# Down phase of a fused attention and feed-forward kernel: another order of the work on four engines

### Which function is being tuned?

```python
xn = _layernorm(x)
x = x + attention(xn, ln_g, ln_b, w_qkv, w_out) + ffn(xn, w_gate, w_up, w_down)

# attention: windows of 128 rows; each looks at itself and both neighbours, 8 heads of 64
qk, v = split(layernorm(xn) * ln_g + ln_b) @ w_qkv.T      # queries and keys are one projection
sim  = einsum(rotate(bq), rotate(bk));  attn = softmax(mask(sim))
out  = einsum(attn, bv) @ w_out.T

# ffn: weights rounded to -1, 0, 1 times a scale, rows of activations rounded to 8 bits
gate = silu(bitlinear(x, w_gate)); up = bitlinear(x, w_up)       # 1024 -> 4096
return bitlinear(gate * up, w_down)                              # 4096 -> 1024
```

### What does the change do?

- TensorE: the values of heads 0 to 3 move ahead of the first half of the qkv projection, from step to step between runs of the down projection; heads 4 to 7 follow it, and in both down functions all values now come before the last `add_attention`. Runs are cut at other places; no run is added or dropped.
- SyncE: the transposes of exponentials 0 to 3 go ahead of `turn_xq`; pieces 0 and 1 go behind the last exponential; piece 2 goes behind the second half of attention.
- ScalarE: pieces are decoded later among the exponentials, and the next input one chunk earlier.
- VectorE: maxima of the scores, bank reads and piece quantisation take another order (the read "P5" comes ahead of the maximum of head 4, the chunk maximum and the scales); `moments` and `variance` move to the gate phase; normalisation and the keys' rotation come one chunk earlier.

```diff
@@ -551,29 +551,28 @@
                     load_x(t + 2)
+                for h in range(4):
+                    turn_exp(tp, h)
                 if t < NT - 1:
                     turn_xq(t + 1)
-                for h in range(5):
+                for h in range(4, 7):
                     turn_exp(tp, h)
-                if t < NT:
-                    turn_piece(t, 0)
-                turn_exp(tp, 5)
-                if t < NT:
-                    turn_piece(t, 1)
-                turn_exp(tp, 6)
-                turn_exp(tp, 7)
                 if t > 4 and t % 2 == 0:
...
                     load_pair_residual(NT - 1)
+                turn_exp(tp, 7)
+                if t < NT:
+                    turn_piece(t, 0)
+                    turn_piece(t, 1)
                 turn_attn(tp, 0)
...
                     store_quarter(t - 2, "Z", 1, 1)
+                turn_attn(tp, 1)
                 if t < NT:
                     turn_piece(t, 2)
-                turn_attn(tp, 1)
                 if t == 4:
...
@@ -860,28 +859,28 @@
                 scores(tp, 6)
-                run(1, rest16["a"], rest_r, 8, 16)
+                run(1, rest16["a"], rest_r, 8, 12)
                 scores(tp, 7)
+                values(tp, 0)
+                run(1, rest16["a"], rest_r, 12, 16)
+                values(tp, 1)
                 e.wait_ge(Vr, read(p, "P6"))
                 run(0, piece(p, "a0"), t3, 0, 8, stop=True).then_inc(Td, 1)
+                values(tp, 2)
                 add_attention(1, a, 1).then_inc(Td, 1)
+                values(tp, 3)
                 if t + 1 < NT:
                     project(t + 1, 0)
-                values(tp, 0)
+                values(tp, 4)
                 e.wait_ge(Vr, read(p, "P7"))
                 run(0, piece(p, "a1"), t4, 0, 8).then_inc(Td, 1)
-                values(tp, 1)
+                values(tp, 5)
                 run(0, rest16["a"], rest_l, 0, 4)
-                values(tp, 2)
-                run(0, rest16["a"], rest_l, 4, 8)
-                values(tp, 3)
-                run(0, rest16["a"], rest_l, 8, 12)
-                values(tp, 4)
-                run(0, rest16["a"], rest_l, 12, 16)
-                values(tp, 5)
+                values(tp, 6)
+                run(0, rest16["a"], rest_l, 4, 10)
+                values(tp, 7)
+                run(0, rest16["a"], rest_l, 10, 16)
                 add_attention(0, a, 0).then_inc(Td, 1)
-                values(tp, 6)
-                values(tp, 7)
                 if t + 1 < NT:
...
@@ -904,24 +903,25 @@
                 scores(tp, 6)
-                run(0, rest16["b"], rest_r, 0, 8)
+                values(tp, 0)
+                run(0, rest16["b"], rest_r, 0, 6)
                 scores(tp, 7)
-                run(0, rest16["b"], rest_r, 8, 16)
+                values(tp, 1)
+                run(0, rest16["b"], rest_r, 6, 11)
+                values(tp, 2)
+                run(0, rest16["b"], rest_r, 11, 16)
+                values(tp, 3)
                 add_attention(0, b, 1).then_inc(Td, 1)
...
                     project(t + 1, 0)
-                values(tp, 0)
+                values(tp, 4)
                 run(1, rest16["b"], rest_l, 4, 8)
-                values(tp, 1)
-                values(tp, 2)
+                values(tp, 5)
                 run(1, rest16["b"], rest_l, 8, 12)
-                values(tp, 3)
-                values(tp, 4)
+                values(tp, 6)
                 run(1, rest16["b"], rest_l, 12, 16)
-                values(tp, 5)
+                values(tp, 7)
                 add_attention(1, b, 0).then_inc(Td, 1)
-                values(tp, 6)
-                values(tp, 7)
                 if t + 1 < NT:
...
@@ -1221,17 +1221,16 @@
                         silu(t, n)
-                        if n == 5 and t < NT - 1:
+                        if n == 4 and t < NT - 1:
                             decode_xq(t + 1)
-                for h in range(5):
+                for h in range(6):
                     soften(tp, h)
...
                     decode_piece(t, 0)
-                soften(tp, 5)
+                soften(tp, 6)
+                soften(tp, 7)
                 if t < NT:
                     decode_piece(t, 1)
-                soften(tp, 6)
-                soften(tp, 7)
                 if t < NT:
...
@@ -1741,63 +1740,65 @@
                         if n == 1:
+                            turn_keys(t)
                             if t > 4 and t % 2:
...
                                 combine(pair_of(t - 3), 3)
-                        if n == 2:
-                            turn_keys(t)
+                        if n == 2 and t < NT - 1:
+                            normalise(t + 1)
+                        if n == 3:
+                            if t < NT - 1:
+                                quantise_x(t + 1)
                             if t > 4 and t % 2:
                                 combine(pair_of(t - 2), 1)
-                        if n == 3 and t < NT - 1:
-                            normalise(t + 1)
-                        if n == 4 and t < NT - 1:
-                            quantise_x(t + 1)
-                        if n == 5 and t > 4 and t % 2:
+                        if n == 4 and t > 4 and t % 2:
                             combine(pair_of(t - 2), 2)
+                        if n == 6 and t + 2 < NT:
+                            moments(t + 2)
+                            variance(t + 2)
                 if t == NT:
                     combine(N_PAIRS - 1, 3)
+                first, second = t > 4 and t % 2, t > 4 and t % 2 == 0
+                p = pair_of(t - 2) if t % 2 else pair_of(t - 3)
                 row_max(tp, 3)
-                if t > 4 and t % 2:
-                    read_bank(pair_of(t - 2), "P1", 0, 1, 0)
+                if first:
+                    read_bank(p, "P1", 0, 1, 0)
+                if second:
+                    read_bank(p, "P5", 0, 0, 1)
+                row_max(tp, 4)
                 if t < NT:
...
                     down_scales(t)
-                row_max(tp, 4)
-                if t > 4 and t % 2 == 0:
-                    read_bank(pair_of(t - 3), "P5", 0, 0, 1)
+                row_max(tp, 5)
+                if first:
+                    read_bank(p, "P6", 0, 1, 1)
                 if t < NT:
                     quantise_piece(t, 0)
-                if t > 4 and t % 2:
-                    read_bank(pair_of(t - 2), "P6", 0, 1, 1)
-                row_max(tp, 5)
+                row_max(tp, 6)
+                row_max(tp, 7)
+                if first:
+                    read_bank(p, "P7", 0, 0, 1)
                 if t < NT:
                     quantise_piece(t, 1)
-                row_max(tp, 6)
-                if t > 4 and t % 2:
-                    read_bank(pair_of(t - 2), "P7", 0, 0, 1)
-                    read_bank(pair_of(t - 2), "W", 1, 0, 1)
-                row_max(tp, 7)
+                if first:
+                    read_bank(p, "W", 1, 0, 1)
+                if second:
+                    read_bank(p, "Z", 0, 1, 1)
+                weigh(tp, 0)
+                if t + 1 < NT:
+                    take_qk(t + 1)
                 if t < NT:
                     quantise_piece(t, 2)
-                if t > 4 and t % 2 == 0:
-                    read_bank(pair_of(t - 3), "Z", 0, 1, 1)
-                if t + 1 < NT:
-                    take_qk(t + 1)
-                weigh(tp, 0)
-                if t < NT:
                     turn_queries(t)
-                if t + 2 < NT:
-                    moments(t + 2)
-                    variance(t + 2)
                 weigh(tp, 1)
...
                     add_half(t - 3)
-                elif t % 2:
-                    read_bank(pair_of(t - 2), "X", 0, 0, 0)
+                elif first:
+                    read_bank(p, "X", 0, 0, 0)
                 else:
-                    read_bank(pair_of(t - 3), "Y", 1, 1, 0)
+                    read_bank(p, "Y", 1, 1, 0)
                 if t + 1 < NT:
```

### Where does the old version spend its time?

How to read it: one execution, slowest core, us unless ns; L and a number is a source line. 1 busy time by engine, 2 the same in 40 slices (tenths; PEclk the granted TensorE clock), 3 DMA queues, 4 the chain that set the end, 5 groups by cost and what they waited for, 6 DMA issues and landing times.

```text
span 3752.0 us, 56266 instructions; the slowest of 8 cores (3737.0 to 3752.0 us)
## 1 busy us (share of the span) xinstructions
PE 3258.4 (87%) x16520; PEld 1497.6 (40%) x16646; DVE 2541.8 (68%) x4875; ACT 1361.3 (36%) x1796; POOL 86.1 (2%) x73
## 2 busy tenths in 40 slices
PE   1476798999899998999999999998999999899898
PEld 0132344444444444444444444444444444444444
DVE  4575776776676676677667667766766776676674
ACT  6673333333332333333333333333333333333332
POOL 2111100000000000000000000000000000000000
PEclk9797899999999999999999999999999999999999
DMA  9783334333333433333333333333333333333323
GB/s 301 233 222 103 73 72 88 79 83 81 74 70 85 89 72 82 88 69 75 86 88 72 82 83 72 73 86 88 76 83 82 73 72 82 89 74 83 80 66 78
DMA packets 766314, 347.89 MB, mean 93 GB/s; under 512 B 722753, under 2 KB 722882, under 8 KB 763714
## 3 DMA queue, kind: packets, MB, share of 16 engines
q1 hardware_dynamic: 754290, 276.13, 33.1%
q0 software_dynamic: 11728, 68.16, 5.7%
HBM read 135.47 MB, written 33.55 MB: 45 GB/s over the span
## 4 chain that ended last, share of the span: by engine, by line
PE 69%; SPq 10%; DMA 8%; issue 5%; DVE 5%; ACT 2%; DVEq 0%; POOL 0%; ACTq 0%; POOLq 0%
PE pF L745 23%; PE pF L757 22%; PE pF L833 12%; PE pS L699 7%; SPq L461 6%; DMA expT<-exp 4%; SPq L452 4%; PE pS L776 2%; PE pF L842 1%; DVE hst L1439 1%; DMA xqT<-rows_b 1%; DMA wd<-wgT 1%; PE pF L792 1%; DVE pS L1523 1%; DVE xr L1505 1%
## 5 line engine op out<-in xcount | busy, mean ns | idle before, releaser
L745 PE MATMUL pF<-wg,xqT 128*128 128x512 fp8e4 x4032 | 980.6, 387 | 11.7 <-ACT gsb L1142 11.5
L757 PE MATMUL pF<-wu,xqT 128*128 128x512 fp8e4 x4032 | 955.8, 380 | 14.9 <-DVE h_sb L1433 8.0
L1142 ACT ACTIVATE gsb<-pF,xst 128x512 f32<-128x512 f32 x510 | 350.2, 687 | 1008.8 <-PE pF L745 979.6
L1433 DVE SCALAR_TENSOR_TENSOR h_sb<-pF,xst,gsb 128x512 f32<-128x512 f32 x504 | 376.8, 748 | 445.3 <-PE pF L757 227.3
L745 PEld LDWEIGHTS pF<-wg,xqT 128*128 128x128 bf16 x4032 | 403.6, 100 | 520.5 <-issue 71.9
L757 PEld LDWEIGHTS pF<-wu,xqT 128*128 128x128 bf16 x4032 | 384.7, 98 | 436.6 <-issue 21.4
L1077 ACT ACTIVATE exp<-pS,nmax 128x384 bf16<-128x384 f32 (+1 forms) x512 | 280.8, 574 | 383.1 <-DVE nmax L1527 374.4
L833 PE MATMUL pF<-wd,hqT 128*128 128x512 fp8e4 x1440 | 349.3, 379 | 28.6 <-DVE xr L1505 28.6
L792 PE MATMUL pF<-vaug,expT 128*128 128x65 bf16 x1504 | 129.2, 199 | 254.0 <-DMA expT<-exp 253.9
L1439 DVE TENSOR_REDUCE hst<-h_sb 128x1 f32<-128x512 f32 x512 | 345.9, 676 | 0.2 <-DVE wu L1300 0.2
L1527 DVE TENSOR_REDUCE nmax<-pS 128x1 f32<-128x384 f32 (+1 forms) x512 | 281.3, 549 | 54.7 <-DVE pS L1519 0.5
(11 more groups left out here) (187 smaller groups left out, 2763.3 us busy)
## 6 DMA issues: line engine op xcount, KB each, us to landing
xb<-x SPq DMA_DIRECT2D x64, 512.0 KB, 3.6
xr<-x SPq DMA_DIRECT2D x64, 512.0 KB, 4.4
y<-xr SPq DMA_DIRECT2D x122, 256.0 KB, 2.3
wd<-wdT POOLq DMA_DIRECT2D x12, 1024.0 KB, 9.7
wide<-wgT POOLq DMA_DIRECT2D x5, 2048.0 KB, 26.4
wide<-wuT POOLq DMA_DIRECT2D x5, 2048.0 KB, 21.9
small<-wdT POOLq DMA_DIRECT2D x16, 512.0 KB, 5.7
expT<-exp SPq DMA_TRANSPOSE x512, 2.3
```

The source lines that it names most:

```text
L745: mm = e.matmul(out=bank(2 * n + 2), lhsT=xqT[x_buffer(t)][:, k * 128:(k + 1) * 128], rhs=wg_sb[:, k, n * 512:(n + 1) * 512], start=(k == ...
L757: mm = e.matmul(out=bank(2 * n + 3), lhsT=xqT[x_buffer(t)][:, k * 128:(k + 1) * 128], rhs=wu_sb[:, k, n * 512:(n + 1) * 512], start=(k == ...
L1142: e.activation(out=g_sb[n % 2][:], in_=source, func=AF.Silu, scale=xst[t % 3][:, 25:26]).then_inc(Ss, 1)
L1433: e.scalar_tensor_tensor(out=h_sb[:, n * 512:(n + 1) * 512], in0=source, scalar=xst[t % 3][:, 26:27], in1=g_sb[n % 2][:], op0=OP.mult, op1 ...
```

### How long did it take before?

| what | value |
|---|---|
| three timed runs | 3750.33, 3869.79, 4046.06 us, median 3869.79 |
| profiled execution: its own time, span | 3753.5 us, 3752.0 us |
| spans of the cores | 3737.0 to 3752.0 us |
| mean granted TensorE clock of the cores | 0.943 to 0.948 |
| busy, share of the span | PE 87%, PEld 40%, DVE 68%, ACT 36%, POOL 2% |
| chain that ended last | PE 69%, SPq 10%, DMA 8%, issue 5%, DVE 5%, ACT 2% |

### What happened to the run time?

Run time went down by 10.8%.

| | before | after |
|---|---|---|
| timed runs, median | 3830.66 us (4 runs) | 3362.09 us (4 runs, 3361.51 to 3364.39) |
| span of the profiled core | 3752.0 us | 3362.8 us |
| its own time | 3753.5 us | 3364.39 us |
| TensorE busy | 3258.4 us | 3132.2 us |
| TensorE not busy (span less busy) | 493.6 us | 230.6 us |

The ratio is 0.8917, with a 95% interval of 0.8834 to 0.9000: 10.8% faster. The ratio rests on two runs of the kernel before, 3750.33 and 3791.53 us, which is why its interval is wide. The experiments were timed against runs of the same kernel near 3755 us; on that base 3362 us is 10.5% faster, and that is the figure to set beside theirs.

What follows compares the result with a forecast made beforehand. The prediction took TensorE to bound the kernel, standing still only in down phases. From 3752 us it took 170 us of waits for exponentials and 44 us for bank reads: 3538, told as 3540 us, between 3465 and 3670.

Steps and rivals of the forecast that it cites:

- 214 us of waits: TensorE's down phases: at least 170 us of waits for exponentials and 44 us for bank reads were expected to go.
- stays out of the sum: Second down phase, clock 0.89 against 1.00: some of that may come back, but it was not counted.
- Waits for exponentials: TensorE's values waiting for transposed exponentials in down phases: at least 170 of 234.6 us in 200 waits should go.
- The mechanism: Down phases: values 0 to 3 before the projection put some 6 us of TensorE's work between heads h and h+4, against 4.06 us.
- The bank read: Down projection runs waiting for VectorE's bank read: moved ahead of a maximum and scales, nearly all of 44 us goes.
- VectorE not the limit: Down phases: VectorE, busy 17.4 and 18.3 us against TensorE's 20.5 and 22.3, should not become the limit.
- The rival that VectorE would hold up the next step's first chunks: Next step's first gate and up chunks: some 5 us a step eats the 4.6 us, near 3770 us; slower had 0.04.

### Why was the prediction wrong: the waits right in kind, the clock left out?

**Forecast and outcome.** The forecast was 3540 us, 3465 to 3670, faster with 0.87. Faster it was, by 389 us instead of 212 us, to 3362 us, below the range. The sum had 214 us of waits and nothing for TensorE's busy time; its idle time fell by 263 us and its busy time by 126 us.

**The main cause of the outcome** is the order on TensorE: values 0 to 3, which free the buffers for the transposes of heads 4 to 7, come ahead of the projection, so that those transposes land under other work. With this order alone the kernel took 3434 us against 3756 us (ratio 0.9141, 0.9122 to 0.9161): 8.6% of the 10.5% that the whole change gives against runs of the same time. Of the 389 us, 263 us are idle time of TensorE that went and 126 us are busy time. Some 100 us of the latter is the same work at a higher clock, which had gone low because of the waits; most of the rest is modelled ends of matmuls ahead of waits, which count as busy.

**The step that failed** was that the low clock "stays out of the sum". The second down phase had a clock of 0.89 against 1.00, and I saw it, but left it at nothing. TensorE's busy time fell from 3258.4 to 3132.2 us with the same matmuls, and it was put at no change: 126 us, the largest error of the sum. Matmuls at half clock fell from 446 to 9 between 400 and 3340 us, and the 492 up to 3740 us had cost 104 us. That the waits had caused it is shown by filling them: unused matmuls ahead of the late values in every step, and all orders as before, brought the clock from 0.943 to 0.979 and left 25 of the 446. With filler in even steps alone half clock stood behind 2 of 27 even and 20 of 27 odd steps. The Trainium skill (TensorE: Matmul & The Clock Gate, section "Wait — 56ns, not 53.3ns?") has N/1.2 ns from one matmul to the next when cold and N/2.4 + 2.5 ns when warm, for 512 columns 427 and 216 ns. The trace agrees: 0.427 us behind the waits of even steps, 8 in 1.73 us in gate phases.

**Waits for exponentials, put at "at least 170 us".** The mechanism was right: the values of head 4 now run 6.58 us behind those of head 0 in an even step, where the round took 4.06 us. The size was low: 234.6 us became 20.8, so 214 us went. Between 400 and 3340 us TensorE's order alone took them from 207.6 to 45.3 us, and the other engines' orders take most of what remains. Those orders with TensorE's old one took about half (207.6 to 110.3 us), so the two are not to be added.

**The bank read, put at 44 us.** Right in kind, 31 us in size: 44.3 us became 13.0. With only this read moved ahead on top of TensorE's order no bank-read wait was left, some 43 us less, and waits for exponentials rose by 18 us on the core looked at; the kernel took 3391 us in its one run instead of 3434 us, and its cores 30 us less in the mean. In the whole change 31 short waits of at most 0.7 us are left, nearly all of them new ones of odd steps. There the chain runs through VectorE, from the moments that now lie in the gate phase to the read "P6", and TensorE's run starts 0.34 us late. Which of VectorE's moves brings this about wasn't tried alone. The kernel after, the chain of waits and the timeline of TensorE at that place (start us, us, what):

```profile
2045.21 0.60 DVE xst L1331
...
2053.69 0.45 DVE pS L1522
2054.71 0.75 DVE xr L1504
2055.59 1.89 PE pF L832 x8
```

```profile
2055.59 1.89 PE L832 MATMUL pF<-diff,xb 128*128 128x512 fp8e4 x8 [0.34 <-DVE xr L1504]
```

**VectorE not the limit.** Right but for these 13 us: it is busy for 17.5 of 21.2 us in an odd down phase and 16.8 of 20.8 us in an even one, though its share of the chain that ended last rose from 5% to 10%. The rival that VectorE would hold up the next step's first chunks by 5 us a step didn't come about: TensorE waited once, for 6.4 us, for the weighed values, and twice, for 7.0 us, before.

**What stays open.** The last 28 to 42 us belong to the other moves on SyncE, ScalarE and VectorE together; which of them carries it wasn't tried, and the 3391 us stand on one run. Nor was it tried which of TensorE's own moves carries its 8.6%; that it is the values of heads 0 to 3 ahead of the projection rests on the times of heads 0 and 4. Why more odd steps run at half clock once even steps are mended (22 of 28 instead of 13 of 26), though their waits hardly changed, wasn't followed further.

### What carries over to other kernels?

Where a buffer of a short ring is freed only late, look for the instruction that frees it and for work that can stand between it and the next use; the waits that it causes can be worth more than they measure. If matmuls behind a group of waits start 0.43 us apart instead of 0.22, the waits cost their own length and the slow matmuls as well: count both, here 263 us and some 100 us. Where the waits can't be removed at once, filling them with unused matmuls shows what the clock is worth.

### What did the runs show of the hardware?

Short waits are enough to lower TensorE's clock when they come close together. In the kernel before, four waits of 1.81, 1.52, 1.60 and 0.94 us within 8.5 us, with runs of matmuls between them, ended in matmuls at 1.2 GHz. Three waits of nearly the same lengths ended either way: 0.16, 1.65 and 1.05 us in one odd step of that kernel were followed by full clock, 0.20, 1.67 and 1.03 us in another by half clock. This is TensorE's timeline; eight matmuls of the projection take 1.89 us at full clock.

```profile
2060.62 0.22 PE L792 MATMUL pF<-vaug,expT 128*128 128x65 bf16 x2 [0.16 <-DMA expT<-exp]
...
2063.41 0.22 PE L792 MATMUL pF<-vaug,expT 128*128 128x65 bf16 x2 [1.65 <-DMA expT<-exp]
2064.68 0.22 PE L792 MATMUL pF<-vaug,expT 128*128 128x65 bf16 x2 [1.05 <-DMA expT<-exp]
2064.91 1.89 PE L699 MATMUL pS<-wqkv,xn2T 128*128 128x512 bf16 x8
...
2170.11 0.25 PE L792 MATMUL pF<-vaug,expT 128*128 128x65 bf16 x3 [0.20 <-DMA expT<-exp]
...
2172.92 0.25 PE L792 MATMUL pF<-vaug,expT 128*128 128x65 bf16 x3 [1.67 <-DMA expT<-exp]
2174.20 0.25 PE L792 MATMUL pF<-vaug,expT 128*128 128x65 bf16 x3 [1.03 <-DMA expT<-exp]
2174.52 2.68 PE L699 MATMUL pS<-wqkv,xn2T 128*128 128x512 bf16 x8
```

So near this size the outcome varies from step to step, and one step proves little. The steps whose down phase starts between 400 and 3340 us, taken together, show the pattern. A step counts as followed by half clock when at least three weight loads behind it have the gap of 0.28 us; the waits are those for exponentials, in the mean of a step.

| kernel | even steps: half clock, waits | odd steps: half clock, waits |
|---|---|---|
| before | 27 of 27, 5.0 us | 13 of 26, 2.8 us |
| new order of TensorE in even steps alone | 2 of 29, 0.8 us | 22 of 28, 2.9 us |
| filler in even steps alone | 2 of 27, 2.3 us | 20 of 27, 2.8 us |
| filler in both kinds of step | 1 of 27, 1.8 us | 0 of 27, 0.4 us |
| new orders of the three other engines alone | 24 of 29, 3.1 us | 2 of 28, 0.7 us |
| new order of TensorE alone | 1 of 30, 0.7 us | 0 of 29, 0.8 us |
| after | 0 of 30, 0.7 us | 1 of 31, 0.0 us |

A kernel with 1920 unused matmuls more was 2.2% faster than the one without them.
